# Two steps of ScalarE and one of VectorE in another order, in a two-layer graph network kernel

**Profile.** How to read it: one execution, slowest core, us unless ns; L and a number is a source line. 1 busy time by engine, 2 the same in 40 slices (tenths; PEclk the granted TensorE clock), 3 DMA queues, 4 the chain that set the end, 5 groups by cost and what they waited for, 6 DMA issues and landing times. The chain is left out here.

```text
span 2727.9 us, 62981 instructions
## 1 busy us (share of the span) xinstructions
PE 2546.7 (93%) x13172; PEld 2124.6 (78%) x13172; DVE 2372.0 (87%) x9130; ACT 2274.7 (83%) x8180; POOL 1640.4 (60%) x1718
## 2 busy tenths in 40 slices
PE   7999999999999999999999999999999698888886
PEld 6777777777888888888888888888888577777775
DVE  6989999998888888888888888899999799899896
ACT  6888888888888888888888888999999577777775
POOL 1035555547777777777777774454445267777775
PEclk9999999999999999999999999999999899999998
DMA  6677767677777777777777777777777566666663
GB/s 213 233 247 236 231 234 238 227 264 243 247 244 232 242 251 232 237 249 231 246 242 242 237 244 241 247 264 267 268 261 265 192 184 190 190 187 191 190 188 111
DMA packets 297254, 625.82 MB, mean 229 GB/s; under 512 B 65402, under 2 KB 170105, under 8 KB 297190
## 3 DMA queue, kind: packets, MB, share of 16 engines
q1 hardware_dynamic: 200832, 492.73, 53.2%
q0 software_dynamic: 65760, 104.47, 14.0%
q10 hardware_dynamic: 30598, 27.94, 3.1%
HBM read 340.08 MB, written 288.51 MB: 230 GB/s over the span
## 5 line engine op out<-in xcount | busy, mean ns | idle before, releaser
L760 PE MATMUL ps_z2b<-w2s_sb,hT 128*128 128x256 f32 x1560 | 376.3, 384 | 6.2 <-ACT hT L890 2.8
L760 PE MATMUL ps_z1a<-w1s_sb,xT_tile 128*128 128x256 f32 x1568 | 375.0, 382 | 3.4 <-DMA xT_tile<-xT 3.0
L665 POOL DMA_INDIRECT listing<-a_val,a_idx x224 | 218.1, 974 | 266.1 <-DVE a_idx L1262 204.5
L760 PE MATMUL ps_z2a<-w2s_sb,hT 128*128 128x256 f32 x1568 | 373.9, 381 | 4.1 <-ACT hT L890 2.5
L760 PE MATMUL ps_z1b<-w1s_sb,xT_tile 128*128 128x256 f32 x1560 | 372.0, 382 | 4.2 <-issue 3.5
L760 PEld LDWEIGHTS ps_z2b<-w2s_sb,hT 128*128 128x128 f32 x1560 | 289.0, 190 | 68.6 <-ACT hT L890 28.2
L760 PEld LDWEIGHTS ps_z2a<-w2s_sb,hT 128*128 128x128 f32 x1568 | 293.9, 190 | 58.6 <-ACT hT L890 17.0
L1207 DVE TENSOR_SCALAR o_tile<-o_tile,mv,rstd 128x256 f32<-128x256 f32 x782 | 303.3, 429 | 14.4
L760 PEld LDWEIGHTS ps_z1a<-w1s_sb,xT_tile 128*128 128x128 f32 x1568 | 283.6, 191 | 37.8 <-DMA xT_tile<-xT 3.7
L760 PEld LDWEIGHTS ps_z1b<-w1s_sb,xT_tile 128*128 128x128 f32 x1560 | 283.0, 191 | 36.5 <-issue 4.0
L1188 DVE BATCH_NORM_STATS2 stats<-o_tile 128x6 f32<-128x256 f32 x782 | 294.5, 419 | 13.4
(11 more groups left out here) (216 smaller groups left out, 6768.5 us busy)
## 6 DMA issues: line engine op xcount, KB each, us to landing
xT_tile<-xT SPq DMA_DIRECT2D x195, 512.0 KB, 5.1
x_tile<-x SPq DMA_DIRECT2D x195, 512.0 KB
h_all<-h_tile SPq DMA_DIRECT2D x195, 512.0 KB
out<-o_tile SPq DMA_DIRECT2D x195, 512.0 KB
self_x<-own ACTq DMA_DIRECT2D x201, 128.0 KB
h_all<-col_out SPq DMA_DIRECT2D x201, 128.0 KB
own<-h_all SPq DMA_DIRECT2D x201, 128.0 KB
x_own<-self_x SPq DMA_DIRECT2D x201, 128.0 KB
```

The costliest lines, as they stand in the source:

```text
L665: nc.gpsimd.indirect_dma_start(listed_at, bass.IndirectOffsetOnAxis(a_idx[n][:, q:q + 1], 0), a_val[n][:, q:q + 1], None, bounds_check=P * ...
L760: last = te.matmul(z[:, r, :], aT[:, r, h, :], w[:, h, :], start=False, stop=(r == 1 and h == H - 1), skip_group_check=seeded)
```

**Starting point.**

- median of 3 executions: 2726.96 us (2726.0 to 2729.79)
- profiled execution, its own time: 2729.53 us
- its span in the profile: 2727.9 us
- busy share of the span: PE 93%, VectorE (DVE) 87%, ScalarE (ACT) 83%, GpSimd (POOL) 60%
- mean granted TensorE clock: 0.992
- PE busy in 900 to 1,500 us: 585.66 of 600 us
- ACT busy in 900 to 1,500 us: 515.88 of 600 us
- DVE busy in 900 to 1,500 us: 510.28 of 600 us

**Task.**

```python
def _sage_conv(x, src, dst, Wl, bl, Wr, num_nodes):
    agg = jax.ops.segment_sum(x[src], dst, num_segments=num_nodes)
    cnt = jax.ops.segment_sum(jnp.ones((src.shape[0],), x.dtype), dst, num_segments=num_nodes)
    mean = agg / jnp.maximum(cnt, 1.0)[:, None]
    out = mean @ Wl.T + bl + x @ Wr.T
    norm = jnp.linalg.norm(out, axis=-1, keepdims=True)
    return out / jnp.maximum(norm, EPS)

h = jax.nn.relu(_sage_conv(x, src, dst, W1l, b1l, W1r, n))
h = _sage_conv(h, src, dst, W2l, b2l, W2r, n)
return _layernorm(x + h, axis=-1)
```

**Patch.** ScalarE's `step` finishes the column pair (`finish`: two relus of 128x256 out of `ps_col`, scaled by `col_rn`) and takes the layer norm's deviation (`deviation`: one square root of 128x2) ahead of the wait for `z1_normed` and the dense relu into `h_tile`, where it did both behind it. VectorE's `step` does the first column sum of the step (four instructions, `run` to `invert`) ahead of `norm_1`, the reciprocal and the clamp that give `z1_normed`, and the remaining sums right behind it.

```diff
@@ ScalarE
             def step(i, k, now=None, before=None, early=False, total=None, seeded=2):
                 u = PAIRS * i + k
                 delayed(act, i, k, 1, early, lambda: copy_hT(u))
+                for block, j in beside(FINISH, k, now, before):
+                    finish(block, j)
+                delayed(act, i, k, 3, early, lambda: deviation(i, k, (k + 1) % 2))
                 act.wait_ge(z1_normed, u + 1)
                 if k % 2 == 0:
                     act.wait_ge(h_out[k // 2], 16 * i)
@@
                 last.then_inc(h_made, 1)
-                for block, j in beside(FINISH, k, now, before):
-                    finish(block, j)
-                delayed(act, i, k, 3, early, lambda: deviation(i, k, (k + 1) % 2))
                 for block, j in beside(MULTIPLY, k, now, before):
@@ VectorE
                 delayed(dve, i, k, 3, early, lambda: normalise(i, k, (k + 1) % 2))
+                sums = [(block, j) for block, columns in beside(SUM, k, now, None) for j in columns]
+                for block, j in sums[:1]:
+                    col["column_sum"](dve, block, j)
                 if not is_tail(i):
                     norm_1(u + 1)
+                for block, j in sums[1:]:
+                    col["column_sum"](dve, block, j)
                 if total is not None and k == CARRY + 1:
                     crossing_base()
                     over_total(dve, total, s, b, v, nc, col)
-                for block, columns in beside(SUM, k, now, None):
-                    for j in columns:
-                        col["column_sum"](dve, block, j)
```

**Forecast.** TensorE was taken to bound the sweep (busy 585.66 of 600 us), so only its waits for ScalarE count. 2727 + 5 lost in blocks - 8 won beside the sorting passes gave about 2724 us, range 2713 to 2739.

**After the run.** New time over old: 1.0068, so slower.

The changed kernel takes 2746.64 us (2744.72 to 2747.78, 4 runs) against 2728.08 us (2726.0 to 2729.79, 4 runs): ratio 1.0068, 95% interval 1.005 to 1.0085. It is slower by 18.6 us. The profiled executions took 2746.38 us (span 2744.8) and 2729.53 us (span 2727.9).

What follows compares the result with a forecast made beforehand.

Steps and rivals of the forecast that it cites:

- The step that failed: Beside the sorting passes: the square root fills 0.2 to 0.3 us of ScalarE's rn waits; 40 steps, 8 us won.
- The second step: Step k = 2 of each block: relu delays the copy 0.84 us, col_rn comes 0.55 us earlier; 5 us lost.
- a mere reordering: Other FINISH steps: col_rn is there when the copy of hT ends; ScalarE does the same work in another order.
- The claim about VectorE: Before k = 2: the first column sum fills VectorE's 0.55 us wait at norm_1, so col_rn comes 0.55 us earlier.
- VectorE's half would add nothing beyond this: Whole kernel: VectorE, like the second layer, adds nothing to the sum of 5 us lost and 8 won.
- The strongest way named for a loss: k = 0 or 1: something else holds VectorE, col_rn is not earlier; 21 us lost against 8 won, 2740 us.

**Why the prediction was wrong.**

The change lost 18.6 us where 3 us of gain were forecast (2724 us, with 2713 to 2739 as the range). The main cause is the deviation's place, that is, where ScalarE's square root of 128x2 for the layer norm stands. With it alone put back behind the dense relu the kernel took 2737.0 us and not 2746.6, 9.7 us less. The other 7.5 us (the kernel before took 2729.5 us beside that run) are what finishing the column pair first costs, less what VectorE's new order gives back, 2.8 us when it was changed alone.

The step that failed is this one: the square root, moved ahead of the dense relu, fills ScalarE's waits for rn (the norms that VectorE makes for that relu) and wins 8 us beside the sorting passes, in the first 655 us. That stretch took 654.9 us against 655.0, so the win was nothing. And the forecast put the 107 plain steps behind the blocks of columns at nothing, where the same move cost 8.3 us (432.8 to 441.1 us; 433.6 with the square root put back). The forecast looked only at what the square root would stand in front of, and not at the place that it left. That was between the relu and the seed copy, in which ScalarE writes the bias over the relu's input once the relu has raised a semaphore. With nothing in between, the seed starts 0.87 us after the relu; an instruction that doesn't wait for the relu starts after 0.73 us. The square root had been filling the 0.14 us between. A square root that computes nothing, put into the same place of the changed kernel, moved the seed from 0.87 to 0.90 us behind the relu, though it takes 0.18 us of the engine.

So ScalarE's part of a plain step grew by 0.14 us, from 3.85 to 3.99. The kernel lost less than that, 0.08 us a step, since TensorE had set the pace before with 3.89 us in most steps.

That it is the wait for the semaphore that delays the seed is argued from the kernel and the traces; no run took that wait out. Another pair bears it out: the square root of the sums (rt) waits in the same way for the accumulator read just before it, whose record starts at 1901.54 us in the kernel before and lasts 0.23, and it starts at 1901.79.

Beside the passes the same gap explains why nothing was won; no run tests this by itself. There the relu of every other step starts when rn comes. Before, relu, square root and seed followed in 0.73 + 0.18 = 0.91 us, now relu and seed in 0.87 us, so a step that waits for rn wins 0.04 us and not 0.2 to 0.3, and one that doesn't loses 0.14. The moved square root also came to wait itself, for VectorE's reciprocal of the deviation before it (5 times, 4.0 us in all, from 80 to 650 us). ScalarE's wait for rn fell from 36.7 to 15.9 us between 400 and 2,100 us, but TensorE's waits for ScalarE's hT, which the forecast wanted to shorten, were 24.5 us from 80 to 650 us where they had been 24.0. A wait that shrinks is no gain if what comes out of it starts at the same time.

The Trainium skill's page "Perfetto Trace Analysis", section "DVE / Act Engine Instruction (TENSOR_ADD, Activation, etc)", says that a record ends when the memory has acknowledged the write, and that the next instruction may begin before that. The traces agree: records of neighbours overlap (relu at 1903.63 for 0.84 us, square root at 1904.36), and those behind a semaphore of the one before do not (relu at 1902.99 for 0.83 us, seed at 1903.86).

The second step was that the pair finished ahead of the relu costs 0.2 to 0.3 us in each of 25 blocks, at step k = 2, because VectorE's early column sum brings col_rn (the norms for the pair) about half a microsecond sooner. Its total came out, 7.3 us over 24 blocks or 0.30 each, but by luck. At k = 2 the kernel lost 0.05 us: the pair started 2.03 us after the copy of hT and not 2.70, so 0.67 us sooner, and the relu put behind it takes 0.71 us from start to start, not the 0.84 us of its record that the forecast used. The other 0.25 us came from step k = 3, which the forecast had called a mere reordering. There the finish waits for col_rn, a wait that the relu had hidden: the profile lists 0.16 us of it, but the engine takes up its next work 0.73 us after the start of the copy of hT, where the relu had followed it after 0.47. The mean behind is needed at once. The claim about VectorE was right: with its old order put back into the changed kernel it took 2758.1 us, the blocks 13.9 us more.

That VectorE's half would add nothing beyond this is not so: alone it took 2723.4 us against 2726.2 us, and its blocks 6.0 us less. The finish moved ahead turned that gain into a loss: with the finish moved too, the blocks took 11.7 us more than with VectorE's half alone. The deviation moved alone (2730.5 against 2729.5 us) won 3.9 us in the blocks, where it fills a wait for rn and other work stands between relu and seed, and lost 7.4 us in the plain steps.

The strongest way named for a loss, col_rn not coming earlier, did not happen. The 1.4 us behind the sweep are within what that stretch varies by from kernel to kernel (589.7 to 592.2 us), though no edit touches it.

**What to carry to other kernels.**

Before a small instruction is moved, ask what it separates: between a write and an instruction of the same engine that waits on its semaphore, it may cost almost nothing, and elsewhere it costs its full time. When two pieces of an in-order engine swap, the one whose input is ready first goes first; put behind a wait, ready work loses the shadow that hid it. Judge a reordering for each kind of step apart, since one move here, the deviation's, won in the blocks and lost in the plain steps. And ask which engine sets the pace of each stretch: an engine that runs just under it, as ScalarE did here with 3.85 us beside TensorE's 3.89, has next to no room for more.

**What the runs showed of the hardware.**

On ScalarE an instruction that waits on the semaphore of the 128x256 pair of relus just before it starts 0.87 us after that pair's start, when the pair's record (0.83 us) has ended; one that doesn't wait starts after 0.73. The 0.14 us don't show as a wait in the profile, because they lie inside the record of the instruction before. A square root of 128x2 with a bias has a record of 0.30 us but takes 0.18 us of the engine, and in that gap it adds only 0.03 to 0.04: the seed came 0.03 us later, and most plain steps took 4.03 us and not 3.99.
